# A vision block on eight cores: keys times tokens in fp32, and x split into fp16 halves after its transpose

**Trace summary.** How to read it: one execution, slowest core, us unless ns; L and a number is a source line. 1 busy time by engine, 2 the same in 40 slices (tenths; PEclk the granted TensorE clock), 3 DMA queues, 4 the chain that set the end, 5 groups by cost and what they waited for, 6 DMA issues and landing times.

```text
span 302.7 us, 4169 instructions; the slowest of 8 cores (300.1 to 302.7 us)
## 1 busy us (share of the span) xinstructions
PE 214.0 (71%) x1426; PEld 162.0 (54%) x1426; DVE 265.4 (88%) x478; ACT 165.9 (55%) x298; POOL 194.9 (64%) x160
## 2 busy tenths in 40 slices
PE   0651667775979679767797797399497987395961
PEld 0331445654867568645585575376376664272650
DVE  3989999899999967796977899969999899949995
ACT  0344664995999676501208795429547674236710
POOL 3076857848888789992928685819817782716521
PEclk9995895976999799997899999779979997778895
DMA  7953000000000000000000000000100001000003
GB/s 145 245 193 128 0 1 2 0 0 3 0 2 1 0 3 0 2 0 0 2 0 0 3 0 0 2 0 0 69 4 1 0 34 38 0 1 2 0 10 129
DMA packets 4104, 7.72 MB, mean 25 GB/s; under 512 B 498, under 2 KB 2548, under 8 KB 3828
## 3 DMA queue, kind: packets, MB, share of 16 engines
q1 hardware_dynamic: 3216, 5.61, 5.8%
q10 hardware_dynamic: 868, 1.86, 2.4%
HBM read 5.36 MB, written 2.10 MB: 25 GB/s over the span
## 4 chain that ended last, share of the span: by engine, by line
DVE 50%; issue 20%; POOL 17%; PE 9%; ACT 3%; POOLq 0%; DVEq 0%
DVE conv L997 6%; POOL late L854 4%; DVE e_keys L1177 4%; DVE sm L1051 4%; DVE y L1213 3%; DVE late L1187 3%; DVE stA L1005 3%; POOL k_lo L821 3%; DVE mx L1031 2%; DVE k_lo L1047 2%; POOL e_keys L815 2%; DVE x_hi L1023 2%; DVE y L1206 2%; PE psP L428 2%; DVE stB L1148 2%
## 5 line engine op out<-in xcount | busy, mean ns | idle before, releaser
L438 PE MATMUL psM<-w2T,x_lo 128*128 128x256 f16 x128 | 34.8, 304 | 15.7 <-DVE e_keys L1177 15.7
L253 PE MATMUL psP<-proj,conv 128*128 128x256 f32 x64 | 25.5, 540 | 26.3 <-DVE conv L997 23.5
L854 POOL TENSOR_TENSOR late<-late,e_keys 128x512 f32<-128x512 f32 x23 | 33.5, 1458 | 7.6 <-ACT e_keys L672 5.6
L1177 DVE SCALAR_TENSOR_TENSOR e_keys<-late,g2c,x_lo 128x512 f16<-128x512 f32 x32 | 38.2, 1194 | 0.1
L659 ACT ACTIVATE late<-psP,b1c,gelu_scale 128x512 f32<-128x512 f32 x32 | 24.8, 774 | 24.2 <-PE psP L428 23.8
L438 PE MATMUL psM<-w2T,e_keys 128*128 128x256 f16 x128 | 34.9, 304 | 0.0
L997 DVE SCALAR_TENSOR_TENSOR conv<-xpad,cols,conv 128x512 f32<-128x512 f32 (+1 forms) x40 | 33.2, 829 | 1.1
L253 PEld LDWEIGHTS psP<-proj,conv 128*128 128x128 f32 x64 | 15.9, 275 | 30.2 <-DVE conv L997 18.1
L438 PEld LDWEIGHTS psM<-w2T,x_lo 128*128 128x128 f16 x128 | 14.0, 109 | 23.7 <-DVE e_keys L1177 14.7
L815 POOL TENSOR_TENSOR e_keys<-e_keys,rs 128x512 f32<-128x512 f32 x16 | 19.8, 1258 | 5.5 <-DVE rs L1058 5.5
L1187 DVE TENSOR_TENSOR late<-late 128x512 f32<-128x512 f32 x24 | 23.1, 961 | 0.0
(11 more groups left out here) (177 smaller groups left out, 675.1 us busy)
## 6 DMA issues: line engine op xcount, KB each, us to landing
late<-in_w SPq DMA_DIRECT2D x2, 1024.0 KB, 7.9
out<-y SPq DMA_DIRECT2D x6, 256.0 KB, 2.1
xpad<-in_x SPq DMA_DIRECT2D x3, 264.0 KB, 12.1
late<-in_wqk ACTq DMA_DIRECT2D x1, 512.0 KB, 11.5
out<-y SPq DMA_DIRECT2D x4, 128.0 KB, 1.7
bc<-in_bc ACTq DMA_DIRECT2D x1, 384.0 KB, 11.5
late<-in_last ACTq DMA_DIRECT2D x1, 384.0 KB, 13.9
xpad<-in_x SPq DMA_DIRECT2D x1, 330.0 KB, 3.9
```

The lines of the kernel that those rows point to most:

```text
L253: mm(psP[j][:, u * D:(u + 1) * D], conv[:, a // 2 % 2, token:token + P], proj[:, j, :], start=(u == 0), stop=False, skip_group_check=True)
L438: ins = mm(psM[t // 2][:, (t % 2) * D:(t % 2 + 1) * D], ga[:, c % HB, t * P:(t + 1) * P], w2T[:, c, :], start=(c == 0 and t % 2 == 0 and g ...
L854: tt(s12[:, 1, :], s12[:, 1, :], sq[:, c % SB, :], ALU.add).then_inc(S["sum_done"], 1)
L1177: stt(g_lo[:, c % HB, :], g[:, c % GB, :], g2c[:, c:c + 1], g_hi[:, c % HB, :], ALU.mult, ALU.subtract).then_inc(S["glo_done"], 1)
```

**Old kernel.**

- times of three runs: 302.96, 310.79, 311.65 us; median 310.79 us
- span of the profiled execution, slowest core: 302.7 us; no time of its own is on record beside the span; of the three runs, the one of 302.96 us stands next to it
- spans of the eight cores: 300.1 to 302.7 us
- VectorE (DVE) busy: 265.4 us, 88%
- TensorE (PE) busy: 214.0 us, 71%
- GpSimd (POOL) busy: 194.9 us, 64%
- ScalarE (ACT) busy: 165.9 us, 55%
- chain of waits, by engine: DVE 50%, issue 20%, POOL 17%, PE 9%, ACT 3%
- sum of keys times tokens closed (`take_m` begins): at 131.4 us
- DVE busy between 106.0 and 131.4 us: 18.99 us of 25.40 us

**Task.**

```python
h = layer0(x)          # depthwise 3x3 conv, 64 -> 256 projection, gelu, rms norm
n = layernorm(h)       # the tokens, called x in the kernel
q, k = softmax(n @ Wq + bq), softmax(n @ Wk + bk)   # over the 16 columns of each head
v = n @ Wv + bv
y = (q @ (k.T @ v)) / (q * k.sum(tokens)).sum(columns) + q     # for each head
h = h + y @ Wo + bo
h = h + ffn(layernorm(h))    # ternary weights, 256 -> 1024 -> 256, gelu
```

**Patch.**

`xn` gets six slots in place of two and is kept in fp32; `x_hi`, `x_lo`, `k_hi`, `k_lo` and the functions that make them are gone. TensorE transposes `xn` in fp32. ScalarE rounds the transposed tokens out of PSUM to fp16 (`xT_hi`), and VectorE subtracts that from PSUM (`xT_lo`). `keys_tokens` is one fp32 product of the normalised keys and `xn`; the keys get five slots in place of three. The two banks `psX` become one tensor. Buffers of the later part that lay in the removed tiles move into `xn` and `e_keys`, and the order of TensorE behind the loop changes.

```diff
-        XR, ER, KR = 6, 3, 2
-        xn = sb("xn", [P, 2, T, D])
-        x_hi, x_lo = ... [P, XR, T, D] F16;  k_hi, k_lo = ... [P, KR, T, D] F16
+        XR, ER = 6, 5
+        xn = sb("xn", [P, XR, T, D])
...
                 def transpose_x(a):
-                    for i, (src, ready) in enumerate(((x_hi, "xhi_done"), (x_lo, "xlo_done"))):
-                        pe.wait_ge(S[ready], a + 1)
-                        need(pe, S["xT_out"], 2 * (a - 1) + i + 1)
-                        for h in range(KH):
-                            for t in range(T):
-                                at = h * TOK + t * P
-                                ins = tr(psX16[i][:, at:at + P], src[:, a % XR, t, h * P:(h + 1) * P], ident16[:])
-                        ins.then_inc(S["xT_done"], 1)
+                    pe.wait_ge(S["xn_done"], a + 1)
+                    need(pe, S["xTlo_done"], a)
+                    for h in range(KH):
+                        for t in range(T):
+                            ins = tr(psX[h][:, t * P:(t + 1) * P], xn[:, a % XR, t, h * P:(h + 1) * P], ident[:])
+                    ins.then_inc(S["xT_done"], 1)
...
                 def keys_tokens(a):
-                    pe.wait_ge(S["khi_done"], 2 * a + 2)
-                    for n, (ka, xa) in enumerate(((k_hi, x_hi), (k_hi, x_lo), (k_lo, x_hi))):
-                        if n == 2:
-                            low, count = low_keys(a)
-                            pe.wait_ge(S[low], count)
-                        for t in range(T):
-                            for h in range(KH):
-                                ins = mm(psM[h][:, 0:D], ka[:, a % KR, t, h * P:(h + 1) * P], xa[:, a % XR, t, :],
+                    pe.wait_ge(S["k_done"], 2 * a + 2)
+                    for t in range(T):
+                        for h in range(KH):
+                            ins = mm(psM[h][:, 0:D], e_keys[:, a % ER, t, h * P:(h + 1) * P], xn[:, a % XR, t, :],
...
                 # TensorE behind the loop
+                transpose_x(GA - 2)
                 logits(GA - 3, 0)
                 logits(GA - 3, 1)
                 keys_tokens(GA - 6)
-                transpose_x(GA - 2)
-                keys_tokens(GA - 5)
                 transpose_x(GA - 1)
                 logits(GA - 2, 0)
                 logits(GA - 2, 1)
-                keys_tokens(GA - 4)
+                keys_tokens(GA - 5)
                 logits(GA - 1, 0)
                 logits(GA - 1, 1)
+                keys_tokens(GA - 4)
                 add_abs()
-                keys_tokens(GA - 3)
                 logits(GA, 0)
                 logits(GA, 1)
+                keys_tokens(GA - 3)
                 keys_tokens(GA - 2)
                 keys_tokens(GA - 1)
...
                 # ScalarE
                 def take_xT(a):
-                    for i, dst in enumerate((xT_hi, xT_lo)):
-                        act.wait_ge(S["xT_done"], 2 * a + i + 1)
-                        fn(dst[:, a, :, :], psX16[i].rearrange("p (h n) -> p h n", h=KH), ACT.Copy).then_inc(S["xT_out"], 1)
+                    act.wait_ge(S["xT_done"], a + 1)
+                    fn(xT_hi[:, a, :, :], psX_pair[:], ACT.Copy).then_inc(S["xThi_done"], 1)
-                def high_keys(i): ...        # and its calls
...
                 # GpSimd
-                def low_x(a): ...            # and its calls
-                def low_keys_out(i): ...     # and its calls
...
                 # VectorE
-                def high_x(a): ...           # and its calls
-                def low_keys_out(i): ...     # and its calls
+                def low_xT(a):
+                    dve.wait_ge(S["xThi_done"], a + 1)
+                    tt(xT_lo[:, a, :, :], psX_pair[:], xT_hi[:, a, :, :], ALU.subtract).then_inc(S["xTlo_done"], 1)
...
                     stats_z(a)
                     variance_z(a)
+                    if a >= 2:
+                        low_xT(a - 2)
...
-                high_x(GA - 2)
-                low_keys_out(GA - 6)
+                low_xT(GA - 2)
                 logits_out(GA - 3)
-                high_x(GA - 1)
                 head_sums(GA - 4)
                 invert_sums(GA - 4)
-                low_keys_out(GA - 5)
+                low_xT(GA - 1)
```

More of the change, by code:

```diff
@@ L81, in vit_block @@
         ident = sb("ident", [P, P])
-        ident16 = sb("ident16", [P, P], F16)
         mask = sb("mask", [P, P])
@@ L150, in vit_block @@
         xn_flat = xn[:].rearrange("p r t c -> p (r t c)")
-        x2 = xn_flat[:, 0:T * D].rearrange("p (t d) -> p t d", t=T)
-        x2T = [x_hi[:].rearrange("p k t d -> p (k t d)"), xn_flat[:, T * D:2 * T * D].bitcast(F16)]
+        x2 = e_flat[:, 3 * T * D:4 * T * D].rearrange("p (t d) -> p t d", t=T)
+        x2T = [xn_flat[:, 0:T * D].bitcast(F16), e_flat[:, 4 * T * D:5 * T * D].bitcast(F16)]
         x2T_hi, x2T_lo = ([t[:, k * KH * TOK:(k + 1) * KH * TOK].rearrange("p (h n) -> p h n", h=KH) for t in x2T] for k in range(2))
[L154 to L157, removed]
+        qT, yT = (xn_flat[:, k * T * D:(k + 1) * T * D].rearrange("p (h t) -> p h t", h=KH) for k in (1, 2))
+        g_hi = xn_flat[:, 3 * T * D:4 * T * D].bitcast(F16)[:, 0:HB * TOK].rearrange("p (k n) -> p k n", n=TOK)
+        y1, h2 = (xn_flat[:, k * T * D:(k + 1) * T * D].rearrange("p (t d) -> p t d", t=T) for k in (4, 5))
         smF = sb("smF", [P, 6, T])
@@ L163, in vit_block @@
         psP = [bank("psP0"), bank("psP1")]
-        psX = [bank("psX0"), bank("psX1")]
+        psX_pair = ctx.enter_context(nc.psum_tensor("psX", [P, KH, 512], F32))
+        psX = [psX_pair[:, h, :] for h in range(KH)]
         psK = [bank("psK0"), bank("psK1")]
         psM = [bank("psM0"), bank("psM1")]
-        psX16 = [p[:].bitcast(F16) for p in psX]
         names = """x_in0 x_in1 x_in2 x_in3 cols_in proj_in rows_in bc_in wqk_in wvo_in w12_in consts const_step prep_step biases weights_ready wqk_centred wv_centred wqk_high
             conv_step proj_done gelu_done ssq_done z_done normA_step varA_done rstdA_done rms_done shiftA_done tot_out xn_done
-            xhi_done xlo_done xT_done xT_out logit_done max_done shift_done exp_done hsum_done rs_done k_done q_done khi_done klo_dve klo_pool m_done
+            xT_done xThi_done xTlo_done logit_done max_done shift_done exp_done hsum_done rs_done k_done q_done m_done
             abs_done tot_done compared w16_done vec_ready rows_done rows_out sums_done folded
@@ L192, in vit_block @@
         ROUNDS = GA // 2
-        def low_keys(i):
-            return ("klo_dve", 2 * i + 2) if i <= GA - 5 else ("klo_pool", 2 * (i - GA + 4) + 2)
         def highs(m, c):
@@ L275, in logits @@
                     w = slice(D, 2 * D) if i < GA else slice(0, D)
-                    pe.wait_ge(S["xT_out"], 2 * a + 2)
+                    pe.wait_ge(S["xTlo_done"], a + 1)
                     ps = logit_bank(i, j)
@@ L293, in keys_tokens @@
                 def keys_tokens(a):
-                    pe.wait_ge(S["khi_done"], 2 * a + 2)
-                    for n, (ka, xa) in enumerate(((k_hi, x_hi), (k_hi, x_lo), (k_lo, x_hi))):
-                        if n == 2:
-                            low, count = low_keys(a)
-                            pe.wait_ge(S[low], count)
-                        for t in range(T):
-                            for h in range(KH):
-                                ins = mm(psM[h][:, 0:D], ka[:, a % KR, t, h * P:(h + 1) * P], xa[:, a % XR, t, :],
-                                         start=(a == 0 and n == 0 and t == 0), stop=(a == GA - 1 and n == 2 and t == T - 1), skip_group_check=True)
+                    pe.wait_ge(S["k_done"], 2 * a + 2)
+                    for t in range(T):
+                        for h in range(KH):
+                            ins = mm(psM[h][:, 0:D], e_keys[:, a % ER, t, h * P:(h + 1) * P], xn[:, a % XR, t, :],
+                                     start=(a == 0 and t == 0), stop=(a == GA - 1 and t == T - 1), skip_group_check=True)
                     ins.then_inc(S["m_done"], 1)
@@ L337, in transpose_m @@
                     pe.wait_ge(S["m_out"], 1)
-                    pe.wait_ge(S["xT_out"], 2 * GA)
+                    pe.wait_ge(S["xTlo_done"], GA)
                     for hx in range(KH):
@@ L595, in norm_z @@
                     act.wait_ge(S["shiftA_done"], a + 1)
-                    need(act, S["xlo_done"], a - 1)
+                    need(act, S["m_done"], a - XR + 1)
+                    if a == 0:
+                        act.wait_ge(S["consts"], 1)
                     for t in range(T):
                         src = z_own[:, 2 * a + t, :] if t < 2 else z_other[:, a % 2, t - 2, :]
-                        ins = fn(xn[:, a % 2, t, :], src, ACT.Identity, scale=smA[:, a, 3, t:t + 1], bias=smA[:, a, 5, t:t + 1])
+                        ins = fn(xn[:, a % XR, t, 0:D - 1], src[:, 0:D - 1], ACT.Identity, scale=smA[:, a, 3, t:t + 1], bias=smA[:, a, 5, t:t + 1])
                     ins.then_inc(S["xn_done"], 1)
                 def take_xT(a):
```

(46 more changed lines are left out.)

**Forecast.** VectorE was taken to bound the first 131 us, GpSimd the end of that part; 4.9 + 4 + 3, about 12 us less, with 1 us given back, takes 303 us to 292 us, 8 times in 10 between 284 and 302 us.

**After the run.** Run time went up by 2.9%.

The changed kernel took 312.23 us in the median of four runs (310.69 to 314.82), against 310.79 us before. Two of the three runs before were in a slower state of the chip, so the ratio goes by fast runs alone: it is 1.029 with an interval of 1.016 to 1.042. The kernel is slower, though it stays unclear whether by more than 2%; 292 us had been forecast.

What follows compares the result with a forecast made beforehand.

Steps and rivals of the forecast that it cites:

- TensorE's total hardly moves: Part on keys: 24 fp16 matmuls at 0.13 us, 3.2 us a unit, give way to an fp32 product of 3.4 us.
- TensorE has air: First 131 us: VectorE sets the pace, busy 20.62 of 21.00 us between 85 and 106 us, while TensorE has idle time.
- The low halves that GpSimd made: End of the part on keys: 4.47 us leave the chain, the last fp32 product adds 3.4 us for 1.06; 3 us net.
- VectorE's net gain of 4.9 us: Part on keys: VectorE loses casts and low halves of 15.8 us and gains eight subtractions of 10.9 us.
- The 4 us from less overlap with GpSimd: Part on keys: VectorE's remaining steps get 4 us shorter, as two-engine overlap seems to stretch them.
- The 1 us given back behind the sum: 1 us of the gain is lost to ternary weight work that had filled idle time.
- The other side that I had named: Eight units each wait about 1.5 us more for one bank pair, fp32 products delay projections: 310 us; over 2% slower, 0.08.

**Why the prediction was wrong.**

Forecast were 292 us, 11 us less than the 303 us of the profiled execution before; measured were 312.23 us, ratio 1.029 (1.016 to 1.042). The main cause of the outcome is the fp32 product of keys and tokens: it makes TensorE the bound of the last 42 us of the part on keys (96.84 to 138.48 us, called the tail), and the clock granted to TensorE there was 0.81 where it had been 1.00. With this product alone run at the old fp16 rate (24 matmuls a unit, other operands), the changed kernel fell from 314.96 to 305.33 us on the same chip; its cores of about the same granted clock fell from 310.1 to 300.9 us, and the sum of keys times tokens closed at 129.1 us in place of 137.5 us. Cores are sorted below by their mean granted clock, as almost all lie near 0.88 or near 0.81; closing times are medians of eight cores unless a core is named.

- **The step that failed: "TensorE's total hardly moves, 3.2 us a unit against 3.4 us".** The new term was right, if by luck (I took the recorded mean of 0.43 us for a source matmul; each is recorded as two, 16 spaced by 0.216 us, and the sum is 3.46 us). The old term was too large: 0.13 us came from a group of eight, in which the full recorded length of the last one (0.27 us) is counted; 24 back to back take 2.62 us, 0.109 us each. So a unit costs 0.84 us more, six units of the tail 5 us, at full clock. The Trainium skill, page "FP8 and Floating Point Precision", section "TensorE Precision Notes", says that true fp32 takes four passes through the array; the trace agrees, with 0.43 us for an fp32 product of 128x256 and 0.109 us for an fp16 one.
- **"TensorE has air" was read from the wrong stretch.** It holds at 85 to 106 us before the change. Between 106.0 and 131.4 us TensorE was already busy 21.03 of 25.40 us, and what held it was waiting for the halves of the keys (1.97 and 0.63 us for low ones, 1.70 us for high ones). The change takes these waits away, and TensorE then works from 96.84 to 138.48 us without a break. The low halves that GpSimd made (4.47 us of the chain before) did leave the chain, but they could only be won up to TensorE's own sum: even at full clock, with the product fed zeros, the sum closed at 131.4 us and not before the 131.0 us of the kernel before.
- **The clock wasn't in the sum.** The tail ran at a granted clock of 1.00 before and 0.81 after: a product of 3.46 us became 4.20 us. With the same fp32 matmuls fed with zeros for seven of eight units, the tail ran at 1.00, 26 of 32 cores had a mean near 0.88 in place of 2 of 32, the sum closed at 131.4 us and the kernel took 303.34 us beside 314.96 us. In one execution of a kernel with a single product moved earlier, two cores that stood at the same 105.89 us closed at 134.0 us (0.82) and 130.0 us (1.00). The Trainium skill, page "TensorE: Matmul & The Clock Gate", part 1, tells of a peak-current limiter that holds a die at 13/16 (0.8125) under dense matmuls on its cores and isn't set off by zeros; the trace agrees in the 0.81 and in the zeros. Real data do not always bring the low clock: with x split first, on another chip, the fp32 product on real data ran the tail at 0.95 to 1.00 on all eight cores. What decides it from chip to chip and run to run stays open.
- **How the two share the loss.** At the high clock the changed kernel's only two such cores on the chip of the comparison take 299.5 us, before 300.6 us: the gain ahead of the tail and the longer tail cancel, and of the 11 us forecast about 1 us is left. At the low clock they take 310.1 against 307.6 us. And the change makes the low clock more frequent: on that chip 30 of 32 cores in four runs had it, where the kernel before had 32 of 56 in seven. On two other chips, where the changed kernel wasn't run, the kernel before had 4 of 56 each. Since the slowest core counts, one pair of cores at the low clock sets the time. The loss needs both: at the low clock with the product at fp16 rate the cores take 300.9 us, and at the high clock with the fp32 matmuls on zeros 298.6 us.
- **The low clock also costs behind the sum.** In the execution with the moved product, the stretch from the close to the end took 164.2 us on two cores with a mean clock of 0.917 and 0.895, and 171.4 to 172.4 us on three cores at 0.805 to 0.814. Why the kernel before loses 7 us on cores at the low clock no trace shows; none of its profiled executions had it.
- **VectorE's net gain of 4.9 us** was sized well: the casts and low halves took 15.4 us and the eight subtractions 9.8 us, not 10.9 us, so 5.6 us net. The last statistics came 3.6 us earlier.
- **The 4 us from less overlap with GpSimd** came about in size, but not where the big steps are: the convolution's step took 1.059 us in the mean before and 1.058 us after, with 33 us less work on GpSimd, while two small steps of the statistics (128x4) fell from 5.2 to 2.1 us and from 2.0 to 1.4 us in all, 3.7 us together. That GpSimd is the reason isn't shown.
- **The 1 us given back behind the sum** wasn't seen: from the close to the end it was 171.3 us before and 170.0 us after, at the lower clock.
- **The other side that I had named, transposes in series through one pair of banks, gave about the right time (310 us) for the wrong reason.** With x split and transposed in fp16 again and the fp32 product kept, the kernel took 310.58 us, 302.4 us on cores near 0.88: no better. The wait before the transposes is real, 3.80 us, and behind it TensorE ran at 0.50, so that 24 logit matmuls took 4.53 us in place of 2.62 us. With a product moved into it that stretch ran at 1.00, and the cores near 0.88 stood at 295.4 us in place of 299.5 us, on another chip; but with the product at fp16 rate the loss went while a wait of 4.09 us stayed.

**What to carry to other kernels.**

Before a change puts work on an engine "with air", add up that engine's work in the very stretch in which the change removes its waits, from spacings of back-to-back instructions and not from means: the engine that waited is the next bound. The fp32 product took 3.46 us a unit here against 2.62 us for the three fp16 ones, so it pays only where the splitting bounds and TensorE does not. And price a stretch that becomes dense on TensorE on all cores at both clocks seen here, 1.00 and 0.81, and not only at the clock of the trace before.

**What the runs showed of the hardware.**

```profile
core 0: 306.1 us, clock 0.805
core 1: 306.0 us, clock 0.808
core 2: 291.9 us, clock 0.917
core 3: 294.3 us, clock 0.895
```

The page of the Trainium skill on the clock ("TensorE: Matmul & The Clock Gate", part 1) has the limiter act on the whole die; in these runs the measurement decides for pairs. The low clock also came with the product at fp16 rate (32 of 32 cores), whose tail had no gaps either, so it isn't a matter of fp32 alone. Nor did a nearly dense tail always bring it: with x split first TensorE was busy 26.1 of 27.0 us at 0.95 to 1.00. And fp32 transposes are cheap: eight of 128x128 took 0.87 us at full clock (85.93 to 86.80 us in the first trace after), spaced by 0.109 us, about as long as the 16 fp16 transposes that they replace (0.89 us, 109.12 to 110.01 us in the trace before).
